# Cross-attention, self-attention and expert layer on one core: the mask rows of seven tiles made from two conversions and small SBUF copies

### What does this kernel compute?

```python
q = jnp.einsum('...i,hio->...ho', query, Wq)        # 16 x 56 rows
k = jnp.einsum('...i,hio->...ho', key, Wk)          # 16 x 1500 rows
v = jnp.einsum('...i,hio->...ho', value, Wv)
logits = jnp.einsum('...ihj,...khj->...hik', q, k) * scale
neg_inf = jnp.where(mask, jnp.float32(0.0), -jnp.inf)   # mask: 16 x 56 x 1500 bytes, one per batch, query and key
probs = jax.nn.softmax(logits + neg_inf[..., None, :, :], axis=-1)
out = jnp.einsum('...hij,...jhk->...ihk', probs, v) @ Wo
...                                                  # then x + out, self-attention over 56 rows, 8 experts
```

### Which lines change?

The host hands over the mask of a batch once, its 56 rows twice (112 rows), instead of seven tiles of 128 rows. GpSimd converts it into two buffers per batch, for tiles of even and of odd number: `mask_bias(b + 2, i)` in step b, whose scores are those of batch b+1. Rows 112 to 127 of a buffer are filled for each tile by two SBUF-to-SBUF transfers of 8 rows, out of rows 8i to 8i+7 of the same buffer (`fill_rest`), started by SyncE when the tile that last used the buffer is masked. The order of SyncE's transfers changes with it. Masking waits for the fill of its tile.

```diff
 NP = 4
 LAG = 2
 KH, VH = SK // 2, NT * D // 2
-RAW_MASKS, MASKS = 3, 2
+RAW_MASKS, MASKS = 1, 2
 FOLD_ORDER = (3, 0, 1, 2)
 FOLD_AT = (21, 21, 22, 23)
 PROJECT_AT = (4, 5, 6, 7)
...
         a_w = sb("a_w", [D, H, D])
         xnT = sb("xnT", [128, PAIRS, D])
         raw_kT = sb("raw_kT", [D, SK])
-        raw_mask = [sb(f"raw_mask{i}", [TR, SK], U8) for i in range(RAW_MASKS)]
-        bias_rows = [sb(f"bias_rows{i}", [TR, SK], BF16) for i in range(MASKS)]
+        raw_mask = [sb(f"raw_mask{i}", [MAIN, SK], U8) for i in range(RAW_MASKS)]
+
+        bias_rows = [sb(f"bias_rows{i}", [TR, SK], BF16) for i in range(2 * MASKS)]
         q_hi = [sb(f"q_hi{i}", [D, TILES, TR], F32R) for i in range(2)]
         q_lo = [sb(f"q_lo{i}", [D, TILES, TR], F32R) for i in range(2)]
         kT_hi = [sb(f"kT_hi{i}", [D, SK], F32R) for i in range(2)]
...
         s_raw_mask = [sem(f"s_raw_mask{i}") for i in range(RAW_MASKS)]
         s_kT_hi, s_kT_lo, s_v_hi, s_v_lo = sem("s_kT_hi"), sem("s_kT_lo"), sem("s_v_hi"), sem("s_v_lo")
         s_bias = sem("s_bias")
+        s_rest = [sem(f"s_rest{i}") for i in range(2 * MASKS)]
         s_q, s_q_hi, s_q_lo = sem("s_q"), sem("s_q_hi"), sem("s_q_lo")
         s_scores, s_masked, s_min = sem("s_scores"), sem("s_masked"), sem("s_min")
         s_exp, s_inv, s_p = sem("s_exp"), sem("s_inv"), sem("s_p")
...
                     sp.wait_ge(s_v_lo, 2 * b)
                 sp.dma_start(raw_v[:], t["ctx"][b]).then_inc(s_raw_v, 16)
 
-            def load_mask(n):
-                if n >= RAW_MASKS:
-                    sp.wait_ge(s_bias, n - RAW_MASKS + 1)
-                sp.dma_start(raw_mask[n % RAW_MASKS][:], t["mask"][n]).then_inc(s_raw_mask[n % RAW_MASKS], 16)
+            def load_mask(b):
+                if b >= RAW_MASKS:
+                    sp.wait_ge(s_bias, 2 * (b - RAW_MASKS + 1))
+                sp.dma_start(raw_mask[b % RAW_MASKS][:], t["mask"][b]).then_inc(s_raw_mask[b % RAW_MASKS], 16)
+
+            def fill_rest(b, i):
+                at = 2 * (b % MASKS) + i % 2
+                if i < 2:
+                    sp.wait_ge(s_bias, 2 * b + i + 1)
+                else:
+                    sp.wait_ge(s_masked, NCH * (TILES * b + i - 1))
+                for h in range(2):
+                    sp.dma_start(bias_rows[at][MAIN + REST * h:MAIN + REST * (h + 1)],
+                                 bias_rows[at][REST * i:REST * (i + 1)]).then_inc(s_rest[at], 16)
 
             load_keys(0)
-            for n in range(RAW_MASKS):
-                load_mask(n)
+            load_mask(0)
             for w, name in ((wv, "wvT"), (wo, "wo")):
                 sp.dma_start(w, t[name]).then_inc(s_wvo, 16)
             load_values(0)
-            for n in range(RAW_MASKS, TILES):
-                load_mask(n)
+            load_mask(1)
+            for i in range(4):
+                fill_rest(0, i)
             load_keys(1)
+            for i in range(4, TILES):
+                fill_rest(0, i)
             for n, w in attn_w.items():
                 sp.dma_start(w[:], t[f"attn_{n}"]).then_inc(s_small, 16)
             for c, name in ((router, "router"), (ln_w, "ln_w"), (cos_t, "cos"), (sin_t, "sin"),
                             (head_sel, "head_sel"), (v_sel, "v_sel")):
                 sp.dma_start(c[:], t[name]).then_inc(s_small, 16)
+            load_keys(2)
+            load_values(1)
+            for i in range(2):
+                fill_rest(1, i)
+            load_mask(2)
             for b in range(B - 1):
+                for i in range(2, 5):
+                    fill_rest(b + 1, i)
+                if b + 3 < B:
+                    load_keys(b + 3)
+                for i in range(5, TILES):
+                    fill_rest(b + 1, i)
                 if b + 2 < B:
-                    load_keys(b + 2)
-                load_values(b + 1)
-                for n in range(TILES * (b + 1), TILES * (b + 2)):
-                    load_mask(n)
+                    load_values(b + 2)
+                    for i in range(2):
+                        fill_rest(b + 2, i)
+                if b + 3 < B:
+                    load_mask(b + 3)
 
             sp.wait_ge(s_o, 2 * B - 2)
             for c, name in ((causal_f, "causal"), (rank_tri, "rank_tri"), (expert_sel_f, "expert_sel")):
...
                 i, c, g = d // NCH, d % NCH, CHUNKS * b + d
                 n = TILES * b + i
                 dve.wait_ge(s_scores, g + 1)
+                at, uses = 2 * (b % MASKS) + i % 2, TILES // 2 + (i % 2 == 0)
                 if c == 0:
-                    dve.wait_ge(s_bias, n + 1)
+                    dve.wait_ge(s_rest[at], 32 * (b // MASKS * uses + i // 2 + 1))
                     if n in (7, 8, 9, 10):
                         dve.wait_ge(s_folded, 2 * len(scores + outT))
                     if n >= SLOTS:
                         before = n - SLOTS
                         dve.wait_ge(s_pT, UNITS * (before // TILES) + (NT if before % TILES < TILES_OF[0] else UNITS))
                 nc.vector.tensor_tensor_reduce(out=p_rows[n % SLOTS][:, c * CH:(c + 1) * CH], in0=scores[g % 2][0:TR, 0:CH],
-                                               in1=bias_rows[n % MASKS][:, c * CH:(c + 1) * CH], scale=1.0, scalar=BIG / 2,
+                                               in1=bias_rows[at][:, c * CH:(c + 1) * CH], scale=1.0, scalar=BIG / 2,
                                                op0=ALU.add, op1=ALU.min, accum_out=min_part[:, n, c:c + 1]) \
                     .then_inc(s_masked, 1)
 
...
                 nc.gpsimd.tensor_tensor(kT_lo[b % 2][:, ks], raw_kT[:, ks], kT_hi[b % 2][:, ks], ALU.subtract) \
                     .then_inc(s_kT_lo, 1)
 
-            def mask_bias(n):
-
-                pool.wait_ge(s_raw_mask[n % RAW_MASKS], 16 * (n // RAW_MASKS + 1))
-                if n >= MASKS:
-                    pool.wait_ge(s_masked, NCH * (n - MASKS + 1))
-                nc.gpsimd.tensor_scalar(bias_rows[n % MASKS][:], raw_mask[n % RAW_MASKS][:], -BIG, BIG, ALU.mult, ALU.add) \
-                    .then_inc(s_bias, 1)
+            def mask_bias(b, i):
+
+                pool.wait_ge(s_raw_mask[b % RAW_MASKS], 16 * (b // RAW_MASKS + 1))
+                if b >= MASKS:
+                    pool.wait_ge(s_masked, NCH * TILES * (b - MASKS + 1))
+                nc.gpsimd.tensor_scalar(bias_rows[2 * (b % MASKS) + i][0:MAIN], raw_mask[b % RAW_MASKS][:], -BIG, BIG,
+                                        ALU.mult, ALU.add).then_inc(s_bias, 1)
 
             def normalise(n):
 
...
             def step(b):
                 for u in range(UNITS):
                     n = TILES * (b + 1)
-                    if u % NCH == 0 and u < CHUNKS - NCH:
-                        mask_bias(n + u // NCH + 1)
-                    if u == CHUNKS and b < B - 2:
-                        mask_bias(n + TILES)
+                    if u in (0, NCH) and b < B - 2:
+                        mask_bias(b + 2, u // NCH)
                     if u >= 6 and u % NCH == 0:
                         normalise(n + u // NCH - 2)
                     if u in (7, 10) and b < B - 2:
...
 
             for c in range(2):
                 split_keys(0, c)
-            mask_bias(0)
-            mask_bias(1)
+            for i in range(2):
+                mask_bias(0, i)
             for i in range(TILES):
-                if i + 2 < TILES:
-                    mask_bias(i + 2)
+                if i in (0, 1):
+                    mask_bias(1, i)
                 if i == 2:
                     for c in range(2):
                         split_values(0, c)
...
                     for c in range(2):
                         split_keys(1, c)
                 normalise(i)
-            mask_bias(TILES)
             for b in range(B - 1):
                 step(b)
 
...
     ctx = np.asarray(ctx_1024)
     wk = np.asarray(L0_ffn_wk)
 
-    rows = np.concatenate([np.tile(np.arange(SQ), (TILES, 2)),
-                           np.tile(np.arange(SQ).reshape(TILES, REST), (1, 2))], axis=1)
     turned = np.arange(D) // DA * DA + (np.arange(D) + DA // 2) % DA
     arrays = {
         "x": c(x),
         "ctxT": c(ctx.transpose(0, 2, 1)),
         "ctx": c(ctx.reshape(B, NT, KT, D).transpose(0, 2, 1, 3)).reshape(B, KT, NT * D),
-        "mask": c(c(mask_BxSxS2_bf1).view(np.uint8)[:, rows]).reshape(B * TILES, TR, SK),
+        "mask": c(np.tile(c(mask_BxSxS2_bf1).view(np.uint8), (1, 2, 1))),
         "wqT": c(np.asarray(L0_xattn_Wq).transpose(2, 0, 1)),
         "wkT": c(np.asarray(L0_xattn_Wk).transpose(2, 0, 1)),
         "wvT": c(np.asarray(L0_xattn_Wv).transpose(2, 0, 1)),
```

### What does the profiler show before the change?

One profiled execution on the slowest core, in us unless ns is written; L12 is line 12 of the kernel. 1 busy time (PEld: TensorE's weight loads), 2 busy tenths in 40 slices (PEclk: granted clock), 3 DMA queues, 4 the chain that ended last, 5 costly groups with the idle time before them and its releaser, 6 DMA issues.

```text
span 973.0 us, 14594 instructions
## 1 busy us (share of the span) xinstructions
PE 894.8 (92%) x5008; PEld 767.1 (79%) x5008; DVE 666.4 (68%) x1773; ACT 558.8 (57%) x1022; POOL 563.1 (58%) x372
## 2 busy tenths in 40 slices
PE   4849999999999999999999998999998689799997
PEld 4638988898898889889888987988885446678886
DVE  3617775777577567757766774776678658689886
ACT  2525675667567566757656674666463125366664
POOL 2746674746658574755766484666450516177664
PEclk9968999999999999999999999999999979799999
DMA  7322212122122212212221222211111000110100
GB/s 190 91 87 59 70 56 81 45 82 83 37 89 63 80 41 81 73 55 87 57 72 56 80 59 69 64 56 56 32 30 48 1 0 14 44 48 11 57 1 20
DMA packets 26053, 56.61 MB, mean 58 GB/s; under 512 B 3420, under 2 KB 20556, under 8 KB 25724
## 3 DMA queue, kind: packets, MB, share of 16 engines
q1 hardware_dynamic: 25980, 55.68, 19.2%
HBM read 55.22 MB, written 0.46 MB: 57 GB/s over the span
## 4 chain that ended last, share of the span: by engine, by line
PE 84%; DVE 7%; issue 4%; POOL 2%; DMA 1%; ACT 1%; SPq 0%; POOLq 0%; DVEq 0%; ACTq 0%
PE pT L385 15%; PE scores L372 8%; PE outT L400 8%; PE scores L373 8%; PE outT L402 8%; PE scores L374 8%; PE outT L401 8%; PE misc L357 3%; PE misc L410 3%; PE scores L607 2%; PE misc L525 1%; PE pT L618 1%; PE pT L619 1%; PE pT L620 1%; PE scores L608 1%
## 5 line engine op out<-in xcount | busy, mean ns | idle before, releaser
L960 DVE TENSOR_TENSOR p_lo<-pT,p_hi 125x512 fp32r<-125x512 f32 (+1 forms) x384 | 239.0, 623 | 168.8 <-ACT p_hi L702 165.8
L702 ACT CAST p_hi<-pT 125x512 fp32r<-125x512 f32 (+1 forms) x384 | 203.6, 533 | 262.1 <-PE pT L385 262.0
L1259 POOL TENSOR_SCALAR bias_rows<-raw_mask 128x1500 bf16<-128x1500 uint8 x112 | 161.4, 1442 | 241.7 <-DMA raw_mask<-in_mask 127.3
L942 DVE CUSTOM_DVE_ANT_0 p_rows<-scores,bias_rows 128x500 f32<-128x500 f32 x336 | 224.9, 670 | 49.3 <-issue 22.2
L385 PEld LDWEIGHTS pT<-ident,p_rows 128*125 128x125 f32 x1344 | 201.3, 189 | 30.6 <-DVE p_lo L960 11.1
L385 PE MATMUL pT<-ident,p_rows 128*125 128x128 f32 x1344 | 215.4, 277 | 5.7 <-DVE p_lo L960 5.7
L372 PE MATMUL scores<-kT_hi,q_hi 128*128 128x500 f32 x336 | 161.4, 480 | 33.0 <-DVE min_part L942 27.0
L693 ACT ACTIVATE p_rows<-p_rows,min_all 128x1500 f32<-128x1500 f32 x112 | 173.9, 1553 | 12.5 <-DVE min_all L950 12.2
L1266 POOL TENSOR_SCALAR p_rows<-p_rows,inv 128x1500 f32<-128x1500 f32 x112 | 170.4, 1524 | 16.4 <-DVE inv L955 9.1
L400 PE MATMUL outT<-p_hi,v_hi 125*128 125x512 f32 (+1 forms) x384 | 148.2, 386 | 0.1
L402 PE MATMUL outT<-p_hi,v_lo 125*128 125x512 f32 (+1 forms) x384 | 141.7, 369 | 0.0
(11 more groups left out here) (182 smaller groups left out, 1201.9 us busy)
## 6 DMA issues: line engine op xcount, KB each, us to landing
raw_mask<-in_mask SPq DMA_DIRECT2D x112, 187.5 KB, 2.5
raw_kT<-in_ctxT SPq DMA_DIRECT2D x16, 750.0 KB, 4.2
raw_v<-in_ctx SPq DMA_DIRECT2D x16, 750.0 KB
up_raw<-in_w_up SPq DMA_DIRECT2D x4, 896.0 KB, 4.6
down_raw<-in_w_down SPq DMA_DIRECT2D x4, 448.0 KB, 5.5
w_left<-in_wqT SPq DMA_DIRECT2D x1, 512.0 KB, 6.4
w_right<-in_wkT SPq DMA_DIRECT2D x1, 512.0 KB, 8.3
w_left<-in_wvT SPq DMA_DIRECT2D x1, 512.0 KB, 11.6
```

Of the source, the lines that this page charges most:

```text
L702: nc.scalar.copy(p_hi[n % NP][:, 0:cols], pT[n % 2][0:KT, 0:cols]).then_inc(s_p_hi, 1)
L942: nc.vector.tensor_tensor_reduce(out=p_rows[n % SLOTS][:, c * CH:(c + 1) * CH], in0=scores[g % 2][0:TR, 0:CH], in1=bias_rows[n % MASKS][:, ...
L960: nc.vector.tensor_tensor(p_lo[n % NP][:, 0:cols], pT[n % 2][0:KT, 0:cols], p_hi[n % NP][:, 0:cols], ALU.subtract).then_inc(s_p_lo, 1)
```

### What were the times without the change?

| | before |
|---|---|
| median of three runs | 981.68 us (976.41 to 984.66) |
| profiled execution, its span | 974.78 us, 973.0 us |
| busy TensorE, VectorE, ScalarE, GpSimd | 894.8, 666.4, 558.8, 563.1 us |
| TensorE busy in 0 to 60 us, 60 to 110 us | 38.88, 40.06 us (granted clock 0.95, 0.86) |
| in 300 to 400 us | TensorE 98.11, VectorE 68.53, ScalarE 64.52, GpSimd 66.64 us |
| masking of a chunk (L942) | 336 times, first at 29.3, last at 718.7 us, 670 ns each |
| mask conversion (L1259, 128 x 1500) | 112 times, 1442 ns each, 161.4 us |
| loaded from HBM | 55.22 MB |

### Faster or slower?

Change in run time: -3.1%.

The changed kernel takes 949.5 us (median of four runs, 948.74 to 950.18) against 980.02 us before (976.41 to 984.66). The ratio is 0.969, with a 95% interval of 0.964 to 0.973, so about 30 us less. The profiled execution of the changed kernel took 950.18 us, its span 948.3 us; the profiled one of before was 5 us under the median of its kind, so the two traces differ by 24.7 us.

The account below looks back on a forecast made before the run. TensorE was taken to set the pace, busy about 98% between 112 and 720 us. First tile 13, start 4 and clock 2 made 19 us, so 981.7 - 19 = 962.5 us as stated, range 950 to 981.

Parts of the forecast that it names:

- the first tile: In the steps, each batch's first mask queues behind the values; 13 of TensorE's 14.6 us of waits counted as won.
- the clock: At the second batch's start, about 2 us of the clock lost after stalls may return.
- the start: Second batch's first tile: first copies wait 9 to 10 us behind keys and values, landing about 69, winning 4 us.
- GpSimd is not on the path: Between 112 and 720 us GpSimd is idle a third anyway, so its 115 us of conversions are not on the path.
- the new waits: In the steps, each tile's copy has 5.4 us to land and fits at some 2.5 us; sixth tile tight.
- The feared loss of 3 us a batch in SyncE's order: SyncE sends copies late; TensorE stands 3 us in each of 15 batches, about 1007 us; slower by over 1%: 0.12.
- the reference: The time of the kernel before, 981.7 us, from which the predicted gain of 19 us was taken off.

### Why was the prediction right in direction and too small?

**The main cause.** Before, the mask of each batch's first tile was queued behind the next values, and the values could start only when GpSimd had split the previous ones. In seven steps the mask came too late: VectorE waited, and TensorE stood 14.6 us in all. In the profiled run four of the seven waits were followed by some 6 us at a mean clock of 0.72, and two steps with such a stretch took, the waiting aside, 1.6 us longer than two without. That is 14.6 + 6.3 = 20.9 of the 21.6 us by which the steps of cross-attention became shorter. Moving just this mask ahead of the values, with all seven conversions a batch kept, took the kernel before from 980.9 to 952.0 us; the change as a whole took it from 980.0 to 949.5.

**Right: the first tile.** The prediction named this wait and counted 13 of the 14.6 us as won. All 14.6 were. It reckoned values and mask at 4.2 and 2.5 us; from the values' start to the mask's conversion it was 9.6 us, so its price was too low. No row shows when the small copies that replaced the mask land in the steps, but in the changed kernel VectorE masks these first tiles 9.8 us after the values' start and waits for nothing, where it took 10.9 to 12.6 us before.

**Wrong: the clock.** The step that failed is the term "about 2 us of the clock lost after stalls may return", set beside the start of the second batch. The clock behind the seven waits in the steps alone gave back 6.3 us. The trace of the kernel before held it: 0.84, 0.50 and 0.81 of the clock in the six microseconds after a wait of 1.89 us. With 6.3 for 2, 14.6 for 13 and 3.8 for 4 the sum is 24.7 us instead of 19, which is what the two traces differ by.

**Right: the start.** 4 us were expected from the second batch's first tile, and 3.8 us came. The first copies of that batch wait 9.40 us behind 1.5 MB of keys and values, as reckoned (9 to 10).

**Half wrong: GpSimd is not on the path.** The claim that GpSimd's 115 us of conversions don't matter, since it is idle a third of the stage, went by an average. In a step of the trace before GpSimd was idle for little more than 1 us from 305 to 322 us, and its order sets when the values may be loaded. With five of a batch's seven conversions cut to 8 columns and nothing else changed, the kernel before took 962.0 instead of 980.9 us. In the changed kernel, though, 126 us of work put back on GpSimd cost the steps nothing (618.3 against 618.5 us), since the mask no longer hangs on it.

**Right: the new waits.** The tile-by-tile copies fit in the time of a tile: from 112 to 700 us nobody waits for one. The feared loss of 3 us a batch in SyncE's order didn't come, although SyncE needs 0.62 us to start each copy of 8 rows. A copy for the very first tile landed in 2.14 us. The Trainium skill, page "DMA: Bandwidth & Descriptors", section "Anatomy of one DMA — SWDGE (gpsimd) path", gives about 2 us as the fixed part of a transfer, told there of those that GpSimd starts; the trace agrees for one that SyncE starts.

**Wrong too: the reference.** The sum was taken off a median of 981.7 us, but its terms came from a profiled run of 974.8 us. Like for like the traces differ by 24.7 us, against 19 predicted, and 981.7 - 24.7 = 957.0 us would have lain in the range of 950 to 981; 30.5 us is the difference of the medians, and it took the time just under the range. A third trace of the kernel before, at 980.0 us, has its extra 6 us behind the last tile of cross-attention (259.4 against 253.1 us, at a mean clock of 0.906 against 0.931), where the change does nothing. In the changed kernel's profiled run that stage took the shorter time (253.8 us), and all four of its runs lie within 1.5 us. So some 6 of the 30 us are probably the clock of another stage and a matter of luck; the median runs of the kernel before have no trace, but the two nearest to it, at 980.8 and 980.9 us, had the same mean clock (0.957 and 0.958) as the third trace (0.958). Why that stage is clocked higher in one run than in another stays open.

### What carries over to other kernels?

Ask of a transfer not how long it takes but what stands ahead of it in its queue, and which engine's work lets that one start: here a mask of 187.5 KB was there only 9.6 us after the 750 KB ahead of it were started, and moving one line of SyncE's order was worth 28.9 us, nearly as much as the whole change (30.5). A bottleneck engine's wait of 2 us may cost almost twice that through its clock, so look at the clock behind the wait too. And look at the granted clock of every run before terms from one trace are taken off a median.

### What did the runs show of the hardware?

- After 10 of 21 waits of TensorE of 1.6 to 3.3 us (three traces of the kernel before) the granted clock fell to 0.50 for some microseconds, which made two steps 1.6 us longer; after the other 11 it stayed at 1.00. Which waits are followed by it changes from run to run at the same place of the program; why isn't shown. After none of 14 waits of 0.5 to 1.0 us (in two of the experiments) did it fall.
- Behind cross-attention the same instructions took 252.2 to 259.8 us in eight traces at mean granted clocks of 0.938 to 0.906; without the time that the clock took it was 235.1 to 236.5 us.
- SyncE took 0.62 us at the median to start a copy of 8 rows of 3000 bytes between rows of SBUF, but for most loads of 750 KB from HBM 0.27 to 0.35 us.
